# Quantised integers of a decoder layer's FFN written as 8-bit values, with the last second norm taken by halves and nine of the FFN's products on GpSimd

**Trace summary.** One profiled execution on the slowest core, in us unless ns is written; L12 is line 12 of the kernel. 1 busy time (PEld: TensorE's weight loads), 2 busy tenths in 40 slices (PEclk: granted clock), 3 DMA queues, 4 the chain that ended last, 5 costly groups with the idle time before them and its releaser, 6 DMA issues.

```text
span 808.9 us, 10685 instructions
## 1 busy us (share of the span) xinstructions
PE 669.4 (83%) x3348; PEld 271.0 (34%) x3350; DVE 618.7 (76%) x1575; ACT 486.2 (60%) x803; POOL 329.2 (41%) x414
## 2 busy tenths in 40 slices
PE   6077978998989989989799899898788899965762
PEld 3043223443322243334232343343222244333331
DVE  7875985578799876586997667569986887627997
ACT  3313646555646878745458788454587676843773
POOL 7303866656666313544563126546604101001403
PEclk9577998999999999999999999999999999986975
DMA  2450342230331432321123223333222520000002
GB/s 91 128 161 25 107 105 75 73 77 23 84 85 43 114 69 72 87 76 26 49 58 83 67 56 82 87 83 105 75 54 62 118 48 4 6 1 0 2 0 104
DMA packets 34887, 53.85 MB, mean 67 GB/s; under 512 B 4368, under 2 KB 25872, under 8 KB 34832
## 3 DMA queue, kind: packets, MB, share of 16 engines
q1 hardware_dynamic: 32912, 51.61, 24.1%
q10 hardware_dynamic: 1920, 1.57, 1.3%
HBM read 36.91 MB, written 14.68 MB: 64 GB/s over the span
## 4 chain that ended last, share of the span: by engine, by line
PE 43%; DVE 19%; POOL 12%; ACT 10%; issue 8%; DMA 6%; SPq 1%; POOLq 0%; ACTq 0%; DVEq 0%
PE ps L1562 9%; POOL probs L707 8%; PE ps L1538 8%; PE ps L1515 7%; DVE dist L1000 5%; PE ps L1399 5%; PE ps L1502 4%; ACT probs L892 4%; PE ps L1495 2%; DMA xT<-in_xT 2%; DMA QS<-mT 2%; PE ps L1542 2%; PE ps L1543 2%; DMA parts_ks<-parts 2%; POOL parts L738 1%
## 5 line engine op out<-in xcount | busy, mean ns | idle before, releaser
L1515 PE MATMUL ps<-KS,QS 96*128 96x512 bf16 x512 | 200.6, 395 | 45.3 <-DVE mx L1000 25.8
L892 ACT ACTIVATE probs<-ps 128x512 f32<-128x512 f32 x256 | 149.2, 597 | 133.4 <-PE ps L1543 95.7
L1000 DVE CUSTOM_DVE_ANT_0 dist<-ps,lp 128x512 bf16<-128x512 f32 x256 | 169.9, 685 | 67.9 <-PE ps L1515 60.2
L707 POOL TENSOR_TENSOR probs<-probs,penT 128x512 f32<-128x512 f32 x128 | 168.0, 1332 | 118.6 <-ACT probs L892 118.4
L1538 PE MATMUL ps<-QS,KS 108*128 108x512 bf16 x512 | 197.6, 388 | 18.2 <-ACT probs L892 11.3
L892 ACT ACTIVATE probs<-ps,mask_col 128x512 f32<-128x512 f32 x256 | 167.1, 690 | 46.3 <-PE ps L1538 43.4
L1000 DVE CUSTOM_DVE_ANT_0 dist<-ps,mask_rest 128x512 bf16<-128x512 f32 x192 | 126.2, 684 | 26.9 <-PE ps L1515 26.6
L1515 PEld LDWEIGHTS ps<-KS,QS 96*128 96x128 bf16 x512 | 50.9, 100 | 194.8 <-DVE mx L1000 115.3
L1538 PEld LDWEIGHTS ps<-QS,KS 108*128 108x128 bf16 x512 | 50.1, 99 | 95.8 <-ACT probs L892 58.6
L1562 PE MATMUL ps<-probs,v_s 128*32 128x512 f32 x512 | 68.9, 609 | 13.9 <-POOL probs L707 13.9
L1562 PE MATMUL ps<-probs,v_c 128*32 128x512 f32 x512 | 68.2, 604 | 0.9 <-ACT probs L892 0.9
(11 more groups left out here) (199 smaller groups left out, 967.0 us busy)
## 6 DMA issues: line engine op xcount, KB each, us to landing
parts_qs<-parts SPq DMA_DIRECT2D x8, 384.0 KB, 2.5
parts_ks<-parts SPq DMA_DIRECT2D x8, 384.0 KB, 2.5
KS<-parts_ks SPq DMA_DIRECT2D x16, 192.0 KB
QS<-parts_qs SPq DMA_DIRECT2D x16, 192.0 KB
parts_kc<-parts SPq DMA_DIRECT2D x8, 384.0 KB, 2.5
KS<-parts_kc SPq DMA_DIRECT2D x16, 192.0 KB
parts_qc<-parts SPq DMA_DIRECT2D x8, 384.0 KB, 2.5
QS<-parts_qc SPq DMA_DIRECT2D x16, 192.0 KB
```

What stands on the lines that cost most here:

```text
L707: g.tensor_tensor(probs[:, T % NP, :], probs[:, T % NP, :], penT[:, MUL_KT.index(kt), :], ALU.mult)\
L892: s_.activation(probs[:, T % NP, :], ps[:, exp_bank(T), :], ACT.Exp, bias=bias)\
L1000: v.tensor_tensor_reduce(out=unused[:, (TG * n + i) % AHEAD, :], in0=ps[:, MAX_BANKS[(TG * n + i) % AHEAD], :], in1=lp[:, t, :] if kind == ...
L1515: mm(ps[:, MAX_BANKS[(TG * n + i) % AHEAD], :], QS[0:SK, slot, j, t * P:(t + 1) * P], KS[0:SK, slot, j, :], start=True, stop=True).then_in ...
```

**Timings so far.**

- time, median of 3 runs: 806.19 us (804.9 to 809.81)
- profiled execution: 810.75 us, its span 808.9 us
- busy over the span: TensorE 83%, VectorE 76%, ScalarE 60%, GpSimd 41%
- product of a hidden tile, 128x512: VectorE 743 ns, GpSimd 1273 ns
- silu of a hidden tile; copy of up for GpSimd: ScalarE 690 ns; 684 ns

**Computes.**

```python
x = layernorm(x + self_attention(x))
x = layernorm(x + cross_attention(x, ctx, mask))
x = layernorm(x + ffn(x))

def act_fake_quant(x, clip):
    scale = sigmoid(clip) * max(abs(x)) / 127.0
    return clip(round(x / scale), -128.0, 127.0) * scale

def ffn(x):                       # x: 4 x 512 x 256, inner size 704
    xq = act_fake_quant(x, clip_x)
    gate = xq @ weight_fake_quant(w_gate).T
    up = xq @ weight_fake_quant(w_up).T
    h = act_fake_quant(silu(gate) * up, clip_down)
    return h @ weight_fake_quant(w_down).T
```

**Modification.** Integers of x and of the hidden values are written by one pass of scaling into a tile of 8-bit type, and copied by a second pass to bf16; the rounding constant and the clips are gone. VectorE makes the hidden integers of the first three inner tiles of row block 0 and all of row block 1, ScalarE the rest. Of the hidden products, GpSimd takes nine in place of eight, by another rule. The last sequence's second norm is made in two halves of two row tiles each, with the statistics of a tile right behind its addition, and two matmuls of its projection are moved ahead of the wait for the second context half. Four small scale operations become one.

```diff
...
@@ -54,6 +55,7 @@
 LN_SHIFT = 43
 
 EPS = 1e-5
+NORMS = 2 * B + 1
 LOW = -3.0e38
 SCALE = 1.0 / math.sqrt(DH)
 FT = B * S // P
@@ -98,6 +100,9 @@
         return [("c2T", *rest, c) for c in range(HC)] \
             + [("wo", *rest, i) for i in range(NT // 2)] \
             + [("x2stats", *rest, t) for t in range(NT)]
+    if what == "ln2" and rest[0] == B - 1:
+        return [job for half in range(2) for job in
+                [("x2", *rest, t) for t in range(2 * half, 2 * half + 2)] + [("last_x2max", half)]]
     if what == "ln2":
         return [("x2", *rest, t) for t in range(NT)] + [("x2max", *rest)]
     if what == "wprep":
@@ -197,9 +202,9 @@
     add(("c", B - 1, 2), at=[(1, ("v", "c", B - 1, 1))], tasks=[(4, 13, ("wo", B - 2))])
     add(("c", B - 1, 3), tasks=[(4, 12, ("ln2", B - 2))])
     add(at=[(5, ("c2T", B - 1, 0)), (9, ("first_half", B - 1))], tasks=[(2, 15, ("wprep", 2))])
-    add(at=[(2, ("sigmoids",))])
-    add(at=[(0, ("c2T", B - 1, 1)), (1, ("second_half", B - 1))]
-        + [(2, ("last_x1", B - 1, t)) for t in range(NT)] + [(3, ("x2stats", B - 1, t)) for t in range(NT)],
+    add(at=[(2, ("sigmoids",)), (15, ("first_half_of", B - 1, 2))])
+    add(at=[(0, ("c2T", B - 1, 1)), (0, ("first_half_of", B - 1, 3)), (1, ("second_half", B - 1))]
+        + [(2, (what, B - 1, t)) for t in range(NT) for what in ("last_x1", "x2stats")],
         tasks=[(4, 4, ("ln2", B - 1))])
     return groups, steps
 
@@ -345,7 +350,8 @@
         h_int = sb("h_int", [P, IT, B * S], BF16, ffn)
         xq = sb("xq", [P, FT, H], BF16, ffn)
         xqT = sb("xqT", [P, HC, B * S], BF16, ffn)
-        x_round = sb("x_round", [P, FT, H], F32, ffn)
+        x_clip = sb("x_clip", [P, FT, H], I8, ffn)
+        h_clip = sb("h_clip", [P, IT, B * S], I8, ffn)
         silu = sb("silu", [P, SILUS, 512], F32, ffn)
         ups = sb("ups", [P, 2, 512], F32, ffn)
         y = sb("y", [P, TC, NT, H], F32, ffn)
...
@@ -485,7 +490,7 @@
 
         def by_pool(n):
 
-            return n % 3 == 2
+            return n % 5 in (1, 3) and n < IT * TC - 2
 
         def pools(n):
 
@@ -680,14 +685,14 @@
 
             chain = norms = 0
 
-            def inverse_deviation():
+            def inverse_deviation(first=0, last=NT - 1):
 
                 nonlocal norms
                 norms += 1
                 pool.wait_ge(var_made, norms)
-                k = norms % 2
-                link(g.tensor_scalar(rstd[:, k, :], mv[:, k, :, 1], EPS, None, ALU.add))
-                g.tensor_tensor(rstd[:, k, :], rstd[:, k, :], minus_half[:, :], ALU.pow).then_inc(rstd_made, 1)
+                k, tiles = norms % 2, slice(first, last + 1)
+                link(g.tensor_scalar(rstd[:, k, tiles], mv[:, k, tiles, 1], EPS, None, ALU.add))
+                g.tensor_tensor(rstd[:, k, tiles], rstd[:, k, tiles], minus_half[:, tiles], ALU.pow).then_inc(rstd_made, 1)
 
             def link(ins):
 
...
@@ -932,34 +940,30 @@
                     s_.activation(ups[0:m, k % 2, :], ps[0:m, 2 * (n % 4) + 1, :], ACT.Copy,
                                   scale=f_scale[0:m, IT + it:IT + it + 1]).then_inc(up_made, 1)
 
-            def integers(tc):
-
-                cols = slice(tc * 512, (tc + 1) * 512)
-                for i, (lo, hi) in enumerate(H_GROUPS):
-                    m = ISZ[lo]
-                    if tc < TC - 1:
-                        act.wait_ge(h_rounded, len(H_GROUPS) * (tc - 1) + i + 1)
-                    else:
-                        act.wait_ge(last_h_rounded, i + 1)
-                    s_.activation(h_int[0:m, lo:hi, cols], h_all[0:m, lo:hi, cols], ACT.Copy, bias=-MAGIC)\
-                        .then_inc(h_ints, 1)
-
-            def rounded(tc):
-
-                for lo, hi in H_GROUPS:
+            def rounded(tc, which):
+
+                for lo, hi in which:
                     m, cols = ISZ[lo], slice(tc * 512, (tc + 1) * 512)
-                    s_.activation(h_all[0:m, lo:hi, cols], h_all[0:m, lo:hi, cols], ACT.Copy, bias=MAGIC,
-                                  scale=scal[0:m, 8:9]).then_inc(h_rounded, 1)
+                    s_.activation(h_clip[0:m, lo:hi, cols], h_all[0:m, lo:hi, cols], ACT.Copy, scale=scal[0:m, 8:9])\
+                        .then_inc(h_rounded, 1)
+
+            def integers(tc, which, made):
+
+                for i, (lo, hi) in enumerate(which):
+                    m, cols = ISZ[lo], slice(tc * 512, (tc + 1) * 512)
+                    act.wait_ge(h_rounded, made + i + 1)
+                    s_.activation(h_int[0:m, lo:hi, cols], h_clip[0:m, lo:hi, cols], ACT.Copy).then_inc(h_ints, 1)
 
             act.wait_ge(h_scale_made, 1)
-            for tc in range(1, TC - 1):
-                rounded(tc)
-                integers(tc)
-            integers(TC - 1)
+            rounded(0, H_GROUPS[1:])
+            integers(0, H_GROUPS[1:], 0)
+            for tc in range(2, TC):
+                rounded(tc, H_GROUPS)
+                integers(tc, H_GROUPS, 2 + len(H_GROUPS) * (tc - 2))
             for tc in range(TC - 1):
                 act.wait_ge(shift_y_made, tc + 1)
-                act.wait_ge(rstd_made, B * 2 + tc + 1)
-                k = (2 * B + tc + 1) % 2
+                act.wait_ge(rstd_made, NORMS + tc + 1)
+                k = (NORMS + tc + 1) % 2
                 for t in range(NT):
                     ins = s_.activation(y[:, tc, t, :], y[:, tc, t, :], ACT.Identity,
                                         bias=shift_y[:, k, t:t + 1], scale=rstd[:, k, t:t + 1])
@@ -1017,14 +1021,14 @@
                     o[:, :, :, 0:DH], rsum[:, :, :].unsqueeze(3).broadcast_to((P, NT, GH, DH)), ALU.mult)\
                     .then_inc(side_free[u % 2], 1)
 
-            def statistics(src, t):
+            def statistics(src, t, first=0, last=NT - 1):
 
                 ins = v.bn_stats(stats[:, t, :], src[:, t, :])
-                if t == NT - 1:
+                if t == last:
                     link(ins)
                     k = (norms[0] + 1) % 2
                     norms[0] += 1
-                    for i in range(NT):
+                    for i in range(first, last + 1):
                         ins = v.bn_aggr(mv[:, k, i, :], stats[:, i, :])
                     ins.then_inc(var_made, 1)
 
@@ -1204,13 +1208,26 @@
                     dve.wait_ge(f_exp, 1)
                     link(v.tensor_scalar(sig[:, :], sig[:, :], 1.0, None, ALU.add))
                     leave(v.reciprocal(sig[:, :], sig[:, :]))
+                elif what == "x2stats" and job[1] == B - 1:
+                    b, t = job[1:]
+                    settle()
+                    statistics(x1[:, b % 2, :, :], t, t // 2 * 2, t // 2 * 2 + 1)
                 elif what == "x2stats":
                     b, t = job[1:]
-                    if b < B - 1:
-                        used(dve, *[unit[("wo", b, i)] for i in range(NT // 2)])
-                    elif t == 0:
-                        settle()
+                    used(dve, *[unit[("wo", b, i)] for i in range(NT // 2)])
                     statistics(x1[:, b % 2, :, :], t)
+                elif what == "x2" and job[1] == B - 1:
+                    b, t = job[1:]
+                    n = norms[0] - 1 + t // 2
+                    dve.wait_ge(rstd_made, n)
+                    leave(v.tensor_scalar(x2[:, NT * b + t, :], x1[:, b % 2, t, :], mv[:, n % 2, t, 0:1],
+                                          rstd[:, n % 2, t:t + 1], ALU.subtract, ALU.mult))
+                elif what == "last_x2max":
+                    half = job[1]
+                    settle()
+                    tiles = slice(NT * (B - 1) + 2 * half, NT * (B - 1) + 2 * half + 2)
+                    v.tensor_reduce(amax[:, B - 1 + half:B + half], x2[:, tiles, :], AX.XY, ALU.max,
+                                    apply_absolute_value=True).then_inc(x2_max, 1)
                 elif what == "x2":
                     b, t = job[1:]
                     normal(x2[:, NT * b + t, :], x1[:, b % 2, t, :], t, x2_made)
...
@@ -1261,20 +1279,15 @@
                 link(v.reciprocal(scal[:, dst + 1:dst + 2], ps[:, 7, 0:1]))
 
             settle()
-            dve.wait_ge(x2_max, B)
-            whole_max(slice(0, B), 0, 5)
+            dve.wait_ge(x2_max, B + 1)
+            whole_max(slice(0, B + 1), 0, 5)
             def quantise_x(c):
                 rows = slice(c * NT, (c + 1) * NT)
-                link(round_to(x_round[:, rows, :], x2[:, rows, :], scal[:, 6:7]))
-                v.tensor_scalar(xq[:, rows, :], x_round[:, rows, :], -MAGIC, None, ALU.add).then_inc(xq_made, 1)
+                link(v.tensor_scalar(x_clip[:, rows, :], x2[:, rows, :], scal[:, 6:7], None, ALU.mult))
+                v.tensor_copy(xq[:, rows, :], x_clip[:, rows, :]).then_inc(xq_made, 1)
 
             quantise_x(0)
-            link(v.tensor_scalar(f_scale[:, 0:IT - 1], w_scale[:, 0:IT - 1], scal[:, 5:6], None, ALU.mult))
-            m = ISZ[-1]
```

(73 more changed lines are left out.)

**After the run.** Change in run time: -1.4%.

The changed kernel takes 796.46 us (793.28 to 798.77, 4 runs) against 806.86 us (804.9 to 809.81, 4 runs): a ratio of 0.9861, 95% interval 0.9831 to 0.9891. Its profiled execution takes 796.88 us with a span of 795.1 us.

What follows compares the result with a forecast made beforehand. The prediction took one engine-to-engine chain in the last 90 us, with VectorE busy for most of it, as the bound. Savings of 3.8, 2.1, 0.4 and 4.6 us sum to 10.9 off 806.2, giving 795.3 us, range 791.0 to 800.0.

Steps and rivals of the forecast that it cites:

- Projection and norm: Last projection and second norm: moved matmuls save some 1.5 us, the norm's 6.4 us becomes about 4; together 3.8 us.
- Quantising x: Before the second transpose of x: three passes become two, four small scale operations become one; 2.1 us saved.
- 8-bit elements at half the rate: VectorE's 8-bit passes: at half the assumed rate, about 3.5 us of the gain goes and 798.8 us is left.
- the way to slower: 8-bit writes cost several times more on both engines, delaying every down product: 810 us; slower by over 1% given 0.04.
- Hidden stage: VectorE loses one product of 0.74 us, nearly full ScalarE gains a copy of 0.68 us; counted as 0.4 us saved.
- one product less on VectorE: In the hidden stage, one product leaves VectorE, taking 0.74 us off its work.
- Hidden integers and down product: Down product: fewer passes, no clips between row stages; last row stage starts about 4.6 us sooner, held by ScalarE's output rows.

**Why the prediction was right.**

The forecast was 795.3 us, from a sum of 10.9 us saved behind the attention; 796.46 us were measured, and in the profiles the part behind the attention fell by 10.65 us, from 91.28 to 80.63. The main cause is that this part is one chain from engine to engine and that the change shortens its links. The larger share is VectorE's passes that are gone: 2.21 us in quantising x and 4.02 in the hidden integers and the down product. The other share is work that moved into waits: 2.09 us in the last projection, where two matmuls went ahead of a wait and TensorE kept its full clock, and 2.52 in the second norm, whose statistics, roots and maximum now overlap.

**Projection and norm, forecast 3.8 us, measured 4.61.** The forecast put some 1.5 us on the two matmuls moved ahead and 2.4 on the norm. That statistics tile by tile and half a maximum shorten VectorE's chain was right: with the norm back in one piece this part took 10.63 us in place of 9.52. That moving two matmuls ahead saves only their own length was too little. With these two put back alone, the projection took 7.70 us in place of 5.62, and the granted clock was at 0.50 (1.2 GHz) instead of 1.00 (2.4 GHz) while its matmuls ran. The forecast had counted matmuls and left the clock as it was.

**Quantising x, forecast 2.1 us, measured 2.21.** The forecast took an 8-bit pass to cost what a 4-byte pass costs, and it does: 0.75 us for the first and 0.69 for the second over 1024 elements; with 4-byte tiles in their place the durations were the same to 0.01 us. With three passes back the stage took 4.53 us in place of 3.06. The rival, 8-bit elements at half the rate, is thereby out. So is the way to slower, 8-bit writes at several times the cost on both engines: ScalarE's passes over the hidden values of a row block took 3.21 us, and 3.23 us before. The Trainium skill's page "VectorE: DVE Perf Modes", section "What auto-detection actually checks", has a mode of two elements per cycle for one source and destination in SBUF whose condition names no element width; the equal durations agree.

**Hidden stage (from the turning of x to the maximum of all hidden values), forecast 0.4 us shorter, measured 0.10 longer.** The step that failed is that one product less on VectorE would show. With the eight products of before in the changed kernel the stage took 30.84 us, with the nine 31.11. The ninth product came with a first one at tile 1 of 24, counted from 0, whose copy of up stands on ScalarE ahead of the last row block of x, and VectorE waited 3.18 us for the next silu. With nine products from tile 4 on the stage took 29.52 and 30.03 us in two kernels; in the second of these TensorE's clock came back to full as late as in the changed kernel, so that 1.08 us are the place of the first product.

**Hidden integers and down product, forecast 4.6 us, measured 4.02.** The mechanism was right. VectorE reached its first row stage (the scaling of the first 512 output rows) 8.11 us after its first pass over the hidden values in place of 9.57, and lost the clips between the row stages; put back alone, these cost 1.99 us. The last row block started when ScalarE's second set of output rows was done, as forecast (784.16 and 784.07 us). What kept the gain under 4.6 us is a wait: VectorE stood 1.16 us for the first down product, 24 matmuls that took 5.41 us at a granted clock of 0.51. With extra matmuls in TensorE's gaps they took 2.90 us, the wait was gone and the stage took 20.32 us, a gain of 5.27.

**What was luck.** The errors were +0.8, +0.1, -0.5 and -0.6 us and nearly cancelled. The attention in front, the same code in all of these kernels, put the start of the last stages anywhere from 713.6 to 718.3 us in the twelve profiles, so a range much narrower than 791 to 800 could not have been relied on. Nor was the 806.2 us that the sum starts from firm: beside the other kernels, the kernel before had medians of 807.96 us (11 runs) and 809.82 us (7 runs).

**What stays open.** A stage's gain and what is left of it at the end differ. Put back one at a time, the matmuls, the norm, the third pass over x and the clips cost 2.09, 1.11, 1.47 and 1.99 us in their stages, and 0.78, 1.64, 0.64 and 2.04 us to the end. Most of the difference lies in the hidden stage and the down product and goes with the moment at which TensorE's clock came back. With the same hidden rule, the hidden stage was shorter the sooner the clock was back after the turning of the second row block of x: 30.29 us at 1.75 us, 30.66 at 2.75, 31.11 at 4.0, 31.66 at 5.0. That the clock can shorten it is shown by the kernel with extra matmuls in TensorE's gaps (29.53 us); why it came back at one moment and not another was not tried, and each of these moments is read from one profile.

**What to carry to other kernels.**

Where several engines hand one chain on, sum the change stage by stage between rows that both traces have; the stages here repeat to 0.1 us where the clock does, while whole runs scatter by 5 us. A write to a narrow type that takes the place of a rounding and a clipping pass is worth the passes it removes from the full engine, whatever the width of an element. Ask of every shortened wait what TensorE did in it: work moved into a wait can save more than its own length in its stage, and a part of that can be lost again where the clock comes back later behind it (2.09 us in the projection, 0.78 us at the end).

**What was not expected.**

- TensorE lost its full clock in the projection of the kernel before although it was idle for no more than 0.9 us at a time there, with 4.20 us busy in the 7.70 us before its last matmuls; with the two moved matmuls in those waits it kept it in nine of the ten profiles of kernels that had them, and in the tenth the clock fell before the first of them ran. The Trainium skill's page "TensorE: Matmul & The Clock Gate", Part 1, says that the chip sets this clock by how busy TensorE has been; the rows agree, also where 74 matmuls that nobody reads shortened the part behind the attention from 80.63 to 77.70 us.
- The same code with the same idle time of 1.52 us after the first down product kept a clock of 1.00 in one kernel and had a mean of 0.69 over the 4 us of the second row block in another. One trace does not settle what the clock of a stage is.
- GpSimd's root over two columns took 0.73 us where that over four took 1.04, so a norm by halves also shortens the root that is waited for.
